# Softmax denominators in phase A: gathered by transfers and inverted once, instead of spread by TensorE and inverted four times

## The chip, the cores and the metric

One core of one Trainium2 chip runs the kernel. The time is device microseconds of one launch. The unit names are those of the profile: PE is TensorE (PEld its weight loads), DVE VectorE, ACT ScalarE, POOL GpSimd, SP SyncE, which here only issues transfers.

## What is computed

Four layers on x of shape (8, 512, 128): softmax attention (phase A), a mixture of 64 experts with 3 per token (B), linear attention (C), the experts again (D). Only phase A's softmax is touched:

```
scores = einsum('bqhd,bkhd->bhqk', q, k) / sqrt(8)      # 16 heads of width 8
scores = where(causal, -inf, scores)
attn = softmax(scores, axis=-1)                         # exp, divided by a sum over keys
out = einsum('bhqk,bkhd->bqhd', attn, v).reshape(B, S, 128)
x = x + out @ Wo.T
```

## The kernel before

The program is written out by hand, one instruction stream per engine, with semaphores between them. Phase A runs `a_body` eleven times (it=0 to 10), a pipeline over the eight batches. In iteration `it` batch a=it is projected (normalise, transpose, q, rotated q, k, rotated k, v), batch b=it-1 has its query-major scores computed for the row maxima, batch c=it-2 its key-major scores, exponentials and products with v, and batch d=it-3 is finished: the denominators, the division, Wo, the residual, a second normalisation and the routing of its tokens to experts. So it=3 to 7 have all four stages; it=8 lacks a; it=9 lacks a and b and does two head groups at a time; it=10 has d alone.

An iteration has 40 units, u=0 to 39. In each unit PE computes one bank of key-major and one of query-major scores (L1487, side by side); ACT takes the exponential of the first (L958, `probs`); DVE takes the maximum of the second (L1212, `bmax`). Two banks circulate between PE and ACT, three between PE and DVE: PE may write unit u's query-major scores when the maximum of u-3 is taken. Smaller steps are hung on the units: `A_ORDER` (L96) names, for each step of PE, the unit behind whose scores it comes and the stage (0 to 3 for a to d). All these steps share two PSUM banks alternately, each waiting for the reader of the one before it in the same bank (`claim`).

The products with v (L1538) of four heads at a time yield, for each head, 8 rows of output and beside them a row of denominators, in a bank of 4 x 32 partitions. ACT copies it to `o_s` (L907, printed as `shared`), one of four groups; the last group is copied at the end of the iteration. In the next iteration the finishing goes like this:

- u=0, step `den`: PE waits for the four copies and multiplies with the selection matrix `sel_d`, which spreads each head's denominator over its 8 output rows (L1500); ACT copies the bank to `den_s` (L901).
- u=1, 3, 5, 7: DVE inverts a quarter each, 128x128, into `rden` (L1205).
- u=10, step `out`: PE selects the outputs with `sel_o` (L1500). DVE multiplies them by `rden` into `attnT` (L1263).
- u=13, step `wo`: PE multiplies with Wo (L1449); DVE adds to `xres` (L1267) and takes statistics (L1146, L1150); POOL turns these into factors (L765 to L768); ACT normalises again at u=19 (L915), PE transposes at u=21.

SP goes through its transfers in program order, all in one queue. In each iteration they are: after the last scores of the iteration before, the second half of batch b's stacks (`load_stacks`, four loads of 192 KB into `qstk` and `kstk`); after step `mt1` (u=2) four transfers of maxima (`maxima_rows`, 4 KB each, needed from u=20); after POOL has split q and k their parts (`write_parts`); then maxima and stacks of the next. Two bulk items stand among them: at the end of it=2 eight loads of expert weights of 512 KB (`prefetch_weights`), at the end of it=3 nine writes of zeros of 768 KB (`zero_rows`). Behind phase A come more weights and the expert biases. DVE, ACT and PE too wait in order: what stands behind a waiting instruction on its engine waits with it.

Of the kernel before, what the change touches and what calls it, by code (L numbers as in the profile page):

```python
# [27 lines left out]
F32 = mybir.dt.float32  # L28
BF16 = mybir.dt.bfloat16
U32 = mybir.dt.uint32  # L30
ALU = mybir.AluOpType
# [3 lines left out]
P = 128  # L35
B, S, D = 8, 512, 128
# [21 lines left out]
QG = 4  # L58
# [27 lines left out]
def key_place(h, i):  # L86

    for k, bank_ in enumerate(KEY_BANKS):
        for hh, ii, at, cols in bank_:
# [5 lines left out]

A_ORDER = (("den", 0, 3), ("mt1", 2, 2), ("xt", 4, 0), ("q", 6, 0), ("qr", 8, 0), ("out", 10, 3), ("k", 12, 0),  # L96
           ("wo", 13, 3), ("kr", 15, 0), ("v", 17, 0), ("xt2", 21, 3), ("mt0", 23, 1), ("lg", 26, 3), ("pos", 33, 3))
A_FIRST = {"xt": -5, "q": -4, "qr": -3, "k": -2, "kr": -1, "v": 1}
# [84 lines left out]
def static(it, n):  # L183

    return isinstance(it, int) and it == n
# [46 lines left out]
def build(nc, x, Wq, Wk, Wv, Wo, Wqk, bqk, bWv, bv, Wn, bn, bWo, bo, gate_w, gate_b, w1, b1, w2, b2,  # L232
          cosT, sinT, out):
    ctx = ExitStack()
    with ctx:
        def sb(name, shape, dt=F32):
            return ctx.enter_context(nc.sbuf_tensor(name, shape, dt))
# [11 lines left out]


        ident = sb("ident", [P, P])
        ident_b = sb("ident_b", [P, P], BF16)
# [54 lines left out]
        sel_o = sb("sel_o", [P, 32])  # L307
        sel_d = sb("sel_d", [P, 32])
        bmax = sb("bmax", [P, BANKS * 4])
# [8 lines left out]
        b2_s = shared[:, 0:PAIRS * D].rearrange("p (q d) -> p q d", d=D)  # L318
        den_s = sb("den_s", [P, S])
        rden = sb("rden", [P, S])  # L320
        attnT = sb("attnT", [P, S])
# [79 lines left out]
        def sems(n, *names):  # L401
            return {s: sem(f"{s}_{n}") for s in names}
# [3 lines left out]
                  "mt_full",  # L406
                  "mparts_ready", "mrows_loaded", "den_full", "den_read", "recip_ready", "out_full", "attn_ready")
        sc_ = sems("c", *both, "nexp_ready", "q_ready", "k_ready", "k_keep_ready", "kn_ready", "kvn_ready", "state_full",
                   "state_ready", "vext_cleared", "var_ready", "factors_ready", "ctx_full",
# [9 lines left out]
        def expert_sems(n):  # L419
# [21 lines left out]

        A_READERS = {"den": (sa["den_read"], 1, 1), "mt1": (sa["mparts_ready"], 2, 2), "xt": (sa["xnT_ready"], 1, 1),
                     "q": (sa["rope_ready"], 4, 1), "qr": (sa["rope_ready"], 4, 2), "out": (sa["attn_ready"], 1, 1),
# [8 lines left out]
        BLOCK_DMAS = 1  # L452
        MROW_DMAS = 4
        STACK_DMAS = 4
        PART_DMAS = len(Q_PARTS)
# [6 lines left out]
        LN1_READY, SPLIT_EARLY, LN1_SECOND_READY, LN1_REST_READY = 1, 2, 3, 4  # L462
        WEIGHTS_READY, LATE_READY = 1, 3

# [28 lines left out]
        def _(sp):  # L493
# [79 lines left out]
            def maxima_rows(b, par, half, parts_of=None):  # L573

                sp.wait_ge(sa["mparts_ready"], b * 2 + half + 1)
                for u in range(2):
                    for part in range(2):
                        if (u, part) == (1, 1) and parts_of is not None:
# [4 lines left out]
                                     mparts[at:at + QG, :]).then_inc(sa["mrows_loaded"], 16)  # L583

            def a_body(it, par, on):
                a, b, c = it, it - 1, it - 2
                if on[1]:
                    wait(sp, sa["score_full"], (b - 1) * BANKS)
                    load_stacks(sa, 1 - par, 1)
                if on[2]:  # L590
                    maxima_rows(c, par, 1)
                if on[0]:
                    write_parts(sa, a, par, 0)
                    write_parts(sa, a, par, 1)
# [73 lines left out]
        def _(pool):  # L668
            link = Chain(pool, pool_chain)

            def select(t, pattern, op, fill, base=0, cm=1):
                link(nc.gpsimd.affine_select(out=t, in_=t, pattern=pattern, compare_op=op, fill=fill, base=base,
                                             channel_multiplier=cm))
# [38 lines left out]
            def routing_constants():  # L712
# [3 lines left out]
                nc.gpsimd.memset(sel_o[:, :], 0.0)  # L716
                nc.gpsimd.memset(sel_d[:, :], 0.0)
                nc.gpsimd.iota(token_no[:, :], pattern=[[K * P, NT]], base=-int(FAR), channel_multiplier=K,
# [15 lines left out]
                select(before[:, :], [[1, P]], ALU.is_gt, 0.0, cm=-1)  # L734
                for t, base in ((sel_o, 0), (sel_d, -DH)):
                    select(t[:, :].rearrange("p (j d) -> p j d", d=DH), [[-32, QG], [-1, DH]], ALU.not_equal, 1.0,
                           base=base)
                fence().then_inc(consts_ready, 1)
# [152 lines left out]
        def _(act):  # L891
# [47 lines left out]
            def a_body(it, par, on):  # L939
                a, b, c, d = it, it - 1, it - 2, it - 3  # L940
                steps = a_steps(it)
                for u in a_units(it):
                    g, j = key_unit(it, u)
                    key_only = static(it, B + 1)
                    if on[2]:
                        act.wait_ge(sa["score_full"], c * BANKS + u + 1)
# [130 lines left out]

            act.wait_ge(weights_ready, LATE_READY)
            act.wait_ge(sc_["k_keep_ready"], 1)
            over_batches(4, c_body)  # L1080
# [9 lines left out]
        def _(dve):  # L1090
# [139 lines left out]
            def a_body(it, par, on):  # L1230
                a, b, c, d = it, it - 1, it - 2, it - 3
                rope_slots = [u for u, (name, _) in a_steps(it).items() if name in ("q", "qr", "k", "kr")]
                for u in a_units(it):
                    if u == 0 and on[2]:
                        join_maxima(c, 1)
                    if u == BANKS // 2 and on[1]:
                        join_maxima(b, 0)
                    if u in (1, 3, 5, 7) and on[3]:
                        reciprocals(d, u // 2)
                    if u in rope_slots and on[0]:  # L1240
# [15 lines left out]
                    if u == 0 and static(it, 3):  # L1256
                        dve.wait_ge(consts_ready, ROUTING_READY)
                        dve.wait_ge(consts_dma, (CONST_DMAS + BIAS_DMAS) * 16)
                    if u == 10 and on[3]:
                        dve.wait_ge(sa["out_full"], d + 1)  # L1260
                        dve.wait_ge(sa["recip_ready"], (d + 1) * 4)
                        wait(dve, sa["wo_full"], d)
                        tt(attnT[:, :], a_bank["out"], rden[:, :], ALU.mult).then_inc(sa["attn_ready"], 1)  # L1263
                    if u == 13 and on[3]:
                        dve.wait_ge(sa["wo_full"], d + 1)
                        xt = xres[:, bass.ds(d * TB, TB), :]
                        tt(xt, tiles(a_bank["wo"]), xt, ALU.add).then_inc(sa["residual_ready"], 1)  # L1267
                        dve.wait_ge(sa["residual_ready"], d + 1)
                        statistics(0, ra, d * TB, d).then_inc(ra["var_ready"], 1)
# [60 lines left out]
            def add_rows(n, b, rows_, k):  # L1330
# [10 lines left out]
                k_keep[:, :], same_head[:, :].rearrange("p (j r d) -> p j r d", j=QG, d=DH)[:, :, :, 0], AX.X, ALU.add))  # L1341
            tt(k_bias[:, :], k_keep[:, :], bq_s[:, 1:2].to_broadcast([P, QG]), ALU.mult).then_inc(sc_["k_keep_ready"], 1)

# [81 lines left out]
        def _(pe):  # L1425
# [85 lines left out]
            def a_body(it, par, on):  # L1511
# [68 lines left out]
                for u in a_units(it):  # L1580
# [243 lines left out]
```

## Time and profile before

| what | us |
|---|---|
| median of three runs | 1020.41 (1018.85 to 1025.65) |
| profiled execution, its time | 1018.28 |
| profiled execution, its span | 1016.5 |
| phase A, first token load of phase B | 474 |
| one iteration, it=4 to 7 | 47.6 |

Busy over the span: PE 71%, DVE 65%, POOL 47%, ACT 43%. A row of a timeline gives start, duration, engine, line, operation, tiles and count, and in square brackets the idle time ahead of it with what ended it. Where two instructions of one engine overlap, the next starts before the first one's printed end.

### The profile page before, as it was taken

How to read it: one execution, taken by the hardware profiler on the slowest of the kernel's cores; microseconds unless marked ns; L12 is line 12 of the kernel's file. 1: busy time of each engine (PE TensorE's matmuls, PEld its weight loads, DVE VectorE, ACT ScalarE, POOL GpSimd, SP SyncE). 2: the span in 40 equal slices, each digit the busy share in tenths (PEclk: the TensorE clock that was granted, in tenths of full speed). 3: DMA queues.
4: the chain of work that ended last, by engine and by line, in shares of the span. 5: the costliest groups of instructions: out<-in, count | busy, mean ns of one | idle time of the engine just before them, and what ended most of it. 6: DMA issues, size and time to landing. Idle time of an engine off the chain costs nothing.

```text
span 1016.5 us, 22189 instructions
## 1 busy us (share of the span) xinstructions
PE 726.0 (71%) x8244; PEld 424.9 (42%) x8244; DVE 664.5 (65%) x1776; ACT 438.6 (43%) x906; POOL 475.2 (47%) x670
## 2 busy tenths in 40 slices
PE   3459988787989887622998837887888751598850
PEld 1234444444444443310554515655556631255430
DVE  5687898989889886440333336799999762133337
ACT  1116666666666665710433413443433221244336
POOL 7734142737465644336333410256666666233335
PEclk9759999999989897955999958999988875799985
DMA  8525856422241400271899471111110037299937
GB/s 308 157 50 107 233 163 244 121 68 85 64 101 39 106 7 5 100 152 24 293 354 328 161 251 41 33 53 55 45 42 9 7 104 150 96 338 346 329 114 266
DMA packets 111161, 141.06 MB, mean 139 GB/s; under 512 B 19609, under 2 KB 71804, under 8 KB 110800
## 3 DMA queue, kind: packets, MB, share of 16 engines
q1 hardware_dynamic: 102864, 131.50, 42.0%
q0 software_dynamic: 8192, 8.15, 2.7%
q8 instruction: 67, 1.10, 0.4%
q14 instruction: 38, 0.31, 0.1%
HBM read 105.13 MB, written 43.25 MB: 146 GB/s over the span
## 4 chain that ended last, share of the span: by engine, by line
DVE 31%; PE 28%; DMA 15%; issue 12%; POOL 7%; ACT 6%; POOLq 0%; SPq 0%; ACTq 0%; DVEq 0%
DMA expert_out<-probs,out_row 13%; DVE bmax L1212 7%; PE bank L1487 6%; PE bank L1538 5%; PE bank L1445 4%; DVE xres L1334 3%; POOL bucket L789 3%; PE bank L1449 3%; ACT xn L915 3%; DVE qstk L1348 2%; PE bank L1734 2%; DVE probs L1348 2%; PE bank L1684 2%; DVE st L1146 2%; PE bank L1500 1%
## 5 line engine op out<-in xcount | busy, mean ns | idle before, releaser
L958 ACT ACTIVATE probs<-bank 128x512 f32<-128x512 f32 x300 | 171.1, 595 | 121.1 <-PE bank L1487 120.7
L789 POOL DMA_INDIRECT bucket<-xn,slot_u x192 | 193.8, 1010 | 61.2 <-issue 61.2
L1212 DVE TENSOR_REDUCE bmax<-bank 128x4 f32<-128x512 f32 x320 | 200.8, 676 | 14.5 <-PE bank L1487 13.9
L1487 PE MATMUL bank<-qstk,kstk 50*128 50x512 bf16 (+3 forms) x512 | 116.4, 311 | 47.3 <-DVE bmax L1212 33.3
L1487 PE MATMUL bank<-kstk,qstk 48*128 48x512 bf16 (+3 forms) x512 | 120.0, 324 | 15.5 <-DVE bmax L1212 15.5
L759 POOL TENSOR_TENSOR pool_scratch<-minus_half 128x1 bf16<-128x1 f32 x98 | 19.5, 200 | 218.1 <-DVE probs L1315 110.6
L1487 PEld LDWEIGHTS bank<-qstk,kstk 50*128 50x128 bf16 x512 | 34.0, 95 | 136.0 <-DVE bmax L1212 89.2
L1538 PE MATMUL bank<-probs,vext 128*32 128x512 f32 (+1 forms) x960 | 86.9, 463 | 0.1
L1315 DVE TENSOR_TENSOR probs<-bank,shared 128x128 f32<-128x128 f32 x64 | 18.6, 291 | 103.8 <-DMA expert_out<-probs,out_row 93.0
L1024 ACT ACTIVATE probs<-probs 128x512 f32<-128x512 f32 x64 | 40.3, 630 | 97.5 <-DVE probs L1306 97.3
L808 POOL DMA_INDIRECT expert_out<-probs,out_row x64 | 63.5, 993 | 35.5 <-issue 35.5
L1440 PE MATMUL bank<-ident,xn 128*128 128x128 f32 x128 | 23.9, 317 | 65.8 <-ACT xn L915 65.5
L915 ACT ACTIVATE xn<-xres,smean,spow 128x128 f32<-128x128 f32 x96 | 39.5, 488 | 65.9 <-POOL smean L768 65.9
L1306 DVE TENSOR_TENSOR probs<-bank,b_s 128x512 f32<-128x512 f32 x64 | 44.0, 688 | 35.5 <-PE bank L1692 34.1
L1487 PE MATMUL bank<-mask_q,near_q 64*128 64x128 bf16 (+1 forms) x320 | 65.4, 219 | 0.0
L1487 PE MATMUL bank<-mask_q,far_q 64*128 64x128 bf16 (+1 forms) x320 | 64.1, 215 | 0.0
L1487 PE MATMUL bank<-mask_k,near_k 64*128 64x128 bf16 (+1 forms) x320 | 63.8, 212 | 0.0
L1487 PE MATMUL bank<-mask_k,far_k 64*128 64x128 bf16 (+1 forms) x320 | 62.5, 208 | 0.0
L1677 PE MATMUL bank<-ident,xb_s 128*128 128x128 f32 x64 | 21.4, 341 | 54.7 <-DMA xb_s<-bucket 54.4
L907 ACT ACTIVATE shared<-bank 128x512 f32<-128x512 f32 x64 | 37.8, 595 | 48.8 <-PE bank L1719 41.7
L1692 PEld LDWEIGHTS bank<-ident,probs 128*128 128x128 f32 x256 | 35.9, 209 | 52.3 <-issue 52.3
L745 POOL TENSOR_TENSOR parts_qs<-rope_q 128x512 bf16<-128x512 f32 x8 | 10.2, 1276 | 86.9 <-DVE rope_q L1245 86.9
(230 smaller groups left out, 1846.2 us busy)
## 6 DMA issues: line engine op xcount, KB each, us to landing
w_own<-L_ffn_w SPq DMA_DIRECT2D x64, 512.0 KB, 5.3
qstk<-L_ffn_w SPq DMA_DIRECT2D x32, 512.0 KB, 5.7
kstk<-L_ffn_w SPq DMA_DIRECT2D x32, 512.0 KB, 5.6
shared<-expert_out SPq DMA_DIRECT2D x13, 768.0 KB, 4.5
expert_out<-shared SPq DMA_DIRECT2D x9, 768.0 KB, 9.8
qstk<-parts_q SPq DMA_DIRECT2D x32, 192.0 KB, 4.0
kstk<-parts_k SPq DMA_DIRECT2D x32, 192.0 KB, 5.0
bucket<-probs SPq DMA_DIRECT2D x2, 2112.0 KB, 14.1
```

Source lines behind the costliest of these rows:

```text
L789: nc.gpsimd.indirect_dma_start(bucket[:, :], bass.IndirectOffsetOnAxis(ap=slot_u[dp][:, j:j + 1], axis=0), xn2[dp][:, j // K, :], None, bo ...
L808: nc.gpsimd.indirect_dma_start(y_d[:, :], bass.IndirectOffsetOnAxis(ap=out_row[:, at:at + 1], axis=0), y_s[:, 1 - par, :], None, bounds_ch ...
L907: nc.scalar.activation(o_s[:, g, :], src, ACT.Copy).then_inc(s["o_copied"], 1)
L915: last = nc.scalar.activation(dst[:, t, 0:D], flat(xres[:, bass.ds(tile0 + t, 1), :]), ACT.Identity, scale=factor(t), bias=offset(t))
L958: nc.scalar.activation(prob_bank(it, g, j), bank[:, score_bank(it, u)[0], :], ACT.Exp, scale=SCALE) \
L1024: nc.scalar.activation(hact[:, par, :, :, :], hpre[:, par, :, :, :], ACT.Gelu) \
L1212: nc.vector.tensor_reduce(bmax[:, at:at + 4], tiles(bank[:, max_bank(it, k)[0], :]), AX.X, ALU.max) \
L1306: tt(hpre[:, par, :, :, :].rearrange("p a c n -> p (a c) n"), bank[:, 6 + par, :].rearrange("p (a n) -> p a n", n=CAP), b1_s[:, bass.ds(q ...
L1348: tt(masked_pair(QG * z + j).rearrange("p b (t n) -> p (b t) n", n=P), SC[:, 2 * z:2 * z + 2, :].rearrange("p b (t n) -> p (b t) n", n=P), ...
L1445: mm(dst, w, xnT[:, :], start=True, stop=True).then_inc(s["proj_full"], 1)
L1487: return mm(*operands[n], start=(n == 0), stop=(n == len(operands) - 1), skip_group_check=True)
L1538: last = mm(dst[32 * j:32 * j + 32, P * i:S], vext[par][:, i, QG * g + j, :], prob_bank(it, g, k)[:, at:at + S - P * i], start=(i == 0), s ...
```

## The change

PE's step `den`, ACT's copy to `den_s` and the four reciprocals go, and `sel_d` with them. In their place SP gathers the four groups' denominator rows out of `o_s` (each 4 rows of 512 numbers) into `den_c`, 128 partitions of 64 numbers, 32 partitions per transfer. DVE inverts this once, at u=6. SP stores the result in a DRAM tensor of 128x64, waits for it, and loads it back with each head's 512 numbers repeated over its 8 partitions. DVE's multiplication moves from u=10 to u=11 and waits for that load; `wo` moves from u=13 to u=14 on PE, its reader on DVE likewise. On SP the gather stands first in the iteration, the store and load behind `maxima_rows`. A semaphore of phase C is merged into another.

```
-A_ORDER = (("den", 0, 3), ("mt1", 2, 2), ("xt", 4, 0), ("q", 6, 0), ("qr", 8, 0), ("out", 10, 3), ("k", 12, 0),
-           ("wo", 13, 3), ("kr", 15, 0), ("v", 17, 0), ...
+A_ORDER = (("mt1", 2, 2), ("xt", 4, 0), ("q", 6, 0), ("qr", 8, 0), ("out", 10, 3), ("k", 12, 0),
+           ("wo", 14, 3), ("kr", 15, 0), ("v", 17, 0), ...
+        rden_d = nc.dram_tensor("reciprocals", (P, S // DH), F32, kind="Internal").ap()
-        sel_d = sb("sel_d", [P, 32])
+        den_c, rden_c = (den_s[:, n * S // DH:(n + 1) * S // DH] for n in range(2))
+        DEN_DMAS = GROUPS
 SP:
+            def gather_denominators(d):
+                sp.wait_ge(sa["o_copied"], (d + 1) * GROUPS)
+                for g in range(GROUPS):
+                    sp.dma_start(den_c[32 * g:32 * g + 32, :],
+                                 o_s[DH:P:32, g, :].rearrange("j (s n) -> j s n", s=DH)).then_inc(sa["den_gathered"], 16)
+            def spread_reciprocals(d):
+                sp.wait_ge(sa["recip_ready"], d + 1)
+                sp.dma_start(rden_d, rden_c).then_inc(sa["recip_stored"], 16)
+                sp.wait_ge(sa["recip_stored"], (d + 1) * 16)
+                sp.dma_start(rden[:, :], rden_d.rearrange("(h s) n -> h (s n)", s=DH).unsqueeze(1)
+                             .to_broadcast([H, DH, S])).then_inc(sa["recip_loaded"], 16)
             def a_body(it, par, on):
-                a, b, c = it, it - 1, it - 2
+                a, b, c, d = it, it - 1, it - 2, it - 3
+                if on[3]:
+                    gather_denominators(d)
                 if on[1]:
                     wait(sp, sa["score_full"], (b - 1) * BANKS)
                     load_stacks(sa, 1 - par, 1)
                 if on[2]:
                     maxima_rows(c, par, 1)
+                if on[3]:
+                    spread_reciprocals(d)
 ACT:
+                    if u == GROUP_BANKS + 3 and on[2]:
+                        wait(act, sa["den_gathered"], c * DEN_DMAS * 16)
-                    if name == "den":
-                        wait(act, sa["recip_ready"], d * 4)
-                        evacuate(den_s[:, :], a_bank["den"], sa["den_full"], d + 1, sa["den_read"])
 DVE:
-            def reciprocals(d, n):
-                if n == 0:
-                    dve.wait_ge(sa["den_read"], d + 1)
-                at = slice(n * P, (n + 1) * P)
-                nc.vector.reciprocal(rden[:, at], den_s[:, at]).then_inc(sa["recip_ready"], 1)
+            def reciprocals(d):
+                dve.wait_ge(sa["den_gathered"], (d + 1) * DEN_DMAS * 16)
+                nc.vector.reciprocal(rden_c, den_c).then_inc(sa["recip_ready"], 1)
-                    if u in (1, 3, 5, 7) and on[3]:
-                        reciprocals(d, u // 2)
+                    if u == 6 and on[3]:
+                        reciprocals(d)
-                    if u == 10 and on[3]:
+                    if u == 11 and on[3]:
                         dve.wait_ge(sa["out_full"], d + 1)
-                        dve.wait_ge(sa["recip_ready"], (d + 1) * 4)
+                        dve.wait_ge(sa["recip_loaded"], (d + 1) * 16)
-                    if u == 13 and on[3]:
+                    if u == 14 and on[3]:
                         dve.wait_ge(sa["wo_full"], d + 1)
 PE:
-                        if name == "den":
+                        if name == "out":
                             pe.wait_ge(sa["o_copied"], (d + 1) * GROUPS)
-                        if name == "den":
-                            select_heads(dst, sel_d, sa["den_full"])
```

## Rows read from the trace of the kernel before

**Rows 1.** The page: its head, and the chain's shares by engine.
```profile
span 1016.5 us, 22189 instructions
...
DVE 31%; PE 28%; DMA 15%; issue 12%; POOL 7%; ACT 6%; POOLq 0%; SPq 0%; ACTq 0%; DVEq 0%
```
**Rows 2.** Busy time by stretch, it=5: length, each engine, PE clock, DMA share, GB/s.
```profile
207.50:255.10 47.60, 39.11 (x494) 20.29 (x494) 42.80 (x103) 30.15 (x60) 27.22 (x34) 1.00 0.30 79
```
**Rows 3.** The tile rden: duration in ns (min/median/max), first and last start.
```profile
L1205 DVE RECIPROCAL rden<-den_s x32: 894/942/953, 114.7 to 431.3; 128x128 f32<-128x128 f32 x32
```
**Rows 4.** Timeline of PE, it=5: den; u=3; u=4; u=13; wo.
```profile
207.52 1.07 PE L1500 MATMUL bank<-shared,sel_d 128*32 128x512 f32 x8 [0.21 <-ACT shared L907]
...
210.59 0.37 PE L1487 MATMUL bank<-qstk,kstk 50*128 50x512 bf16 x1 [0.97 <-ACT probs L958]
...
211.54 0.23 PE L1487 MATMUL bank<-qstk,kstk 50*128 50x128 bf16 x1 [0.45 <-DVE bmax L1212]
...
222.58 0.39 PE L1487 MATMUL bank<-qstk,kstk 50*128 50x512 bf16 x1
...
223.01 1.16 PE L1449 MATMUL bank<-wT,attnT 128*128 128x128 f32 x8
```
**Rows 5.** Timeline of ACT, start of it=5, and den_s in it=9.
```profile
206.87 0.60 ACT L907 ACTIVATE shared<-bank 128x512 f32<-128x512 f32 x1 [0.87 <-PE bank L1538]
...
209.38 0.58 ACT L901 ACTIVATE den_s<-bank 128x512 f32<-128x512 f32 x1
209.85 1.08 ACT L958 ACTIVATE probs<-bank 128x512 f32<-128x512 f32 x2
...
211.28 0.57 ACT L958 ACTIVATE probs<-bank 128x512 f32<-128x512 f32 x1
...
395.85 0.60 ACT L901 ACTIVATE den_s<-bank 128x512 f32<-128x512 f32 x1 [0.76 <-PE bank L1500]
```
**Rows 6.** Timeline of DVE, it=5: the first reciprocal.
```profile
209.99 0.95 DVE L1205 RECIPROCAL rden<-den_s 128x128 f32<-128x128 f32 x1 [1.61 <-ACT den_s L901]
```
**Rows 7.** Timeline of SP (issues): weights' end, clearings, it=5's stack loads and maxima.
```profile
109.42 2.11 SPq L537 DMA_DIRECT2D w_own<-L_ffn_w  x1
...
145.42 9.77 SPq L526 DMA_DIRECT2D expert_out<-shared  x9
...
206.23 0.94 SPq L570 DMA_DIRECT2D kstk<-parts_k  x2
211.40 2.43 SPq L582 DMA_DIRECT2D qstk<-mbuf  x4
```
**Rows 8.** Transfers: KB each, median us from issue to landing; the first within 112:130.
```profile
qstk<-parts_q SPq DMA_DIRECT2D x2, 192.0 KB, 10.9
...
expert_out<-probs,out_row POOLq DMA_INDIRECT x64, 5.1
xres<-L_attn_a_x SPq DMA_DIRECT2D x1, 256.0 KB, 2.6
...
xn<-L_attn_a_Wq SPq DMA_DIRECT2D x1, 64.0 KB, 2.3
```
**Rows 9.** Busy time by stretch in it=3 and it=4; DMA share and GB/s stand last.
```profile
120.00:125.00 5.00, 5.00 (x58) 2.08 (x59) 4.69 (x9) 2.28 (x4) 1.25 (x2) 1.00 0.96 159
...
165.00:170.00 5.00, 5.00 (x50) 2.14 (x50) 4.88 (x8) 2.79 (x6) 0.00 (x0) 1.00 0.73 192
```
**Rows 10.** Timeline of PE: it=8's u=15, and wo in it=9.
```profile
364.79 0.22 PE L1487 MATMUL bank<-qstk,kstk 50*128 50x128 bf16 x1
...
405.59 1.16 PE L1449 MATMUL bank<-wT,attnT 128*128 128x128 f32 x8
```
**Rows 11.** Timelines of ACT, DVE and POOL in it=10: copies, end of statistics, factors.
```profile
425.82 1.08 ACT L907 ACTIVATE shared<-bank 128x512 f32<-128x512 f32 x2 [0.96 <-PE bank L1538]
...
436.94 0.37 DVE L1150 BATCH_NORM_AGGREGATE st<-st 128x2 f32<-128x6 f32 x4
...
440.73 0.22 POOL L765 TENSOR_TENSOR smean<-st,minus_one 128x4 f32<-128x4 f32 x1
```

More of the change, by code:

```diff
@@ L91, in key_place @@
                 return k, at
-A_ORDER = (("den", 0, 3), ("mt1", 2, 2), ("xt", 4, 0), ("q", 6, 0), ("qr", 8, 0), ("out", 10, 3), ("k", 12, 0),
-           ("wo", 13, 3), ("kr", 15, 0), ("v", 17, 0), ("xt2", 21, 3), ("mt0", 23, 1), ("lg", 26, 3), ("pos", 33, 3))
+A_ORDER = (("mt1", 2, 2), ("xt", 4, 0), ("q", 6, 0), ("qr", 8, 0), ("out", 10, 3), ("k", 12, 0),
+           ("wo", 14, 3), ("kr", 15, 0), ("v", 17, 0), ("xt2", 21, 3), ("mt0", 23, 1), ("lg", 26, 3), ("pos", 33, 3))
 A_FIRST = {"xt": -5, "q": -4, "qr": -3, "k": -2, "kr": -1, "v": 1}
@@ L406, in build @@
                   "mt_full",
-                  "mparts_ready", "mrows_loaded", "den_full", "den_read", "recip_ready", "out_full", "attn_ready")
-        sc_ = sems("c", *both, "nexp_ready", "q_ready", "k_ready", "k_keep_ready", "kn_ready", "kvn_ready", "state_full",
+                  "mparts_ready", "mrows_loaded", "den_gathered", "recip_ready", "recip_stored", "recip_loaded", "out_full", "attn_ready")
+        sc_ = sems("c", *both, "nexp_ready", "q_ready", "k_ready", "kn_ready", "kvn_ready", "state_full",
                    "state_ready", "vext_cleared", "var_ready", "factors_ready", "ctx_full",
@@ L439, in build @@
         y_v = y_d.rearrange("(n p k) d -> p n (k d)", p=P, k=K)
-        A_READERS = {"den": (sa["den_read"], 1, 1), "mt1": (sa["mparts_ready"], 2, 2), "xt": (sa["xnT_ready"], 1, 1),
+        A_READERS = {"mt1": (sa["mparts_ready"], 2, 2), "xt": (sa["xnT_ready"], 1, 1),
                      "q": (sa["rope_ready"], 4, 1), "qr": (sa["rope_ready"], 4, 2), "out": (sa["attn_ready"], 1, 1),
@@ L462, in build @@
         LN1_READY, SPLIT_EARLY, LN1_SECOND_READY, LN1_REST_READY = 1, 2, 3, 4
-        WEIGHTS_READY, LATE_READY = 1, 3
+        WEIGHTS_READY, LATE_READY, KEEP_READY = 1, 3, 4
         spare_banks = [flat(t)[:, n * S:(n + 1) * S] for t in yrows for n in range(TB * K * D // S)] \
@@ L716, in routing_constants @@
                 nc.gpsimd.memset(sel_o[:, :], 0.0)
-                nc.gpsimd.memset(sel_d[:, :], 0.0)
                 nc.gpsimd.iota(token_no[:, :], pattern=[[K * P, NT]], base=-int(FAR), channel_multiplier=K,
@@ L734, in routing_constants @@
                 select(before[:, :], [[1, P]], ALU.is_gt, 0.0, cm=-1)
-                for t, base in ((sel_o, 0), (sel_d, -DH)):
-                    select(t[:, :].rearrange("p (j d) -> p j d", d=DH), [[-32, QG], [-1, DH]], ALU.not_equal, 1.0,
-                           base=base)
+                select(sel_o[:, :].rearrange("p (j d) -> p j d", d=DH), [[-32, QG], [-1, DH]], ALU.not_equal, 1.0)
                 fence().then_inc(consts_ready, 1)
@@ L1076, in c_body @@
                     take_heads(c, QG - 1)
-            act.wait_ge(weights_ready, LATE_READY)
-            act.wait_ge(sc_["k_keep_ready"], 1)
+            act.wait_ge(weights_ready, KEEP_READY)
             over_batches(4, c_body)
@@ L1341, in _ @@
                 k_keep[:, :], same_head[:, :].rearrange("p (j r d) -> p j r d", j=QG, d=DH)[:, :, :, 0], AX.X, ALU.add))
-            tt(k_bias[:, :], k_keep[:, :], bq_s[:, 1:2].to_broadcast([P, QG]), ALU.mult).then_inc(sc_["k_keep_ready"], 1)
+            tt(k_bias[:, :], k_keep[:, :], bq_s[:, 1:2].to_broadcast([P, QG]), ALU.mult).then_inc(weights_ready, 1)
             def mask_scores(c, j):
```

## The prediction

> **What bounds the kernel now.** I read the page first, then the tiles that the change touches, then the timelines of each engine over one iteration, then transfers. The page's chain is split almost evenly between DVE and PE [rows 1], so neither alone sets phase A. The table of stretches says that DVE is busy 42.8 of the 47.6 us of a steady iteration [rows 2], and the row of the tile says what goes: 32 reciprocals of 0.94 us, four per batch [rows 3]. That tempts one to book 3.8 us per iteration. The timelines say otherwise. An iteration's u=0 to 9 on PE is shown for it=5 (five iterations, it=3 to 7, have this pattern; all eight from it=3 to 10 finish a batch). Behind the copy of the last product, ACT works without a gap from 206.87 to 211.85 [rows 5]: copy, exp, four normalisations, den_s, two exps, the maxima, an exp. PE waits 0.97 us for it before u=3 and 0.45 us before u=4 for a bmax that stood behind the first reciprocal [rows 4]; that reciprocal itself waited 1.61 us for den_s [rows 6]. After u=4 no gap of PE to u=17 is charged to DVE. The other three reciprocals are hidden behind PE.
>
> **What goes, per steady iteration.** PE's den matmuls take 1.07 us [rows 4], but they stand where PE waits for ACT anyway. Taking den_s out brings every later exp on ACT forward by 0.48 us (a 0.58 us copy whose successor starts 0.47 later [rows 5]). So u=3 comes 0.48 earlier. u=4 then follows exp 2 and no longer the reciprocal: another 0.45 to 0.5. From there PE is the bound, and everything follows 0.95 us earlier. The upper bound is all PE idle and the den matmuls, 0.97 + 0.45 + 1.07 = 2.5 us; the lower is nothing. I take 0.95, since ACT's contiguous 5 us stands next in line. DVE's saved 3.77 - 0.5 us (one reciprocal of half the columns, about half of 0.94 us) is worth nothing beyond this: PE covers it. If PE did not, it would be the first rival. Dropping sel_d, one more dram tensor and the merged weights_ready semaphore sit outside any tight stretch: nothing. Without den the banks keep their partners (the chain den, xt, qr only loses its head): nothing. wo at u=14 instead of u=13 swaps it with one unit's scores, 0.43 us [rows 4], and the order of PE's work is otherwise kept; ACT's second normalisation waits for u=19 anyway: nothing.
>
> **What is added: one chain of three transfers.** SP issues four gathers once the last product is copied; DVE inverts at u=6; SP stores, waits, loads; DVE multiplies at u=11. No row shows these transfers. The nearest for the small ones, a 64 KB load on an empty queue, lands in 2.3 us, a 256 KB load in 2.6 [rows 8]. The far end for a store in small pieces to DRAM is the scattered row write, 5.1 us [rows 8]; its queue is POOL's and is shared with the weights, so I take the near end, 2.3, and keep 5.1 for the range. On SP an issue costs 0.44 to 0.6 us (four maxima rows 2.43 [rows 7]).
> For it=5 the copy ends at 207.47 [rows 5]. Gathers issue to 209.3, the last lands at about 211.2. The stack loads, whose issue ended at 207.17 [rows 7], move behind the gathers, to 211.2; they are wanted at u=20, so that is free. The maxima rows follow at their old time, to 213.83 [rows 7]. DVE reaches u=6 at about 212.7 (u=5 on PE starts at 212.57 - 0.95, plus 0.43 of scores and 0.64 for their maximum), so the inverse is ready at 213.3: SP, not DVE, is late by half a microsecond. Store 213.8 to 216.1; load to 218.8: 11.3 us behind the copy. Without stack loads and maxima rows in its way the same chain takes 9.3.
> When is it wanted? u=14 must not wait for the maximum of u=11, which stands behind the multiplication. Before, u=13 starts at 222.58 and its scores take 0.43 [rows 4]; without wo between, u=14 would start at 223.01, and 0.95 earlier by the gain, 222.06. Minus 0.69 and 0.64 us of DVE, the multiplication must start by 220.7. Margin 1.9 us: it=5, 6 and 7 keep 0.95 each, **-2.9 us**.
>
> **Where the queue is not empty.** All SP's transfers share one queue. In it=3 the first 4 MB of expert weights were issued up to 111.5 [rows 7], and a stack load issued then lands after 10.9 us [rows 8]. From 120 to 125 the queue moves 159 GB/s [rows 9], 0.8 MB, which is the four stack loads of 192 KB: so the weights end near 120. The gathers, issued from 112.2, land at about 121.2, where DVE wants them at 117.4; the inverse is ready at 121.8; the store sits behind the stack loads and lands at about 126.3, the load at 129.0. The latest harmless start is 220.7 - 95.3 = 125.4. So 3.6 late, less the 0.95: **+2.6 us**. Behind DVE's waits stand its maxima, and PE behind those. In it=4 the nine clearings issued from 145.42 [rows 7] run to about 165.4 (0.96 MB follow in the next five microseconds, [rows 9]). The gathers land at 166.6, DVE is then 1.5 late, which the three-deep ring of maxima takes; the load lands at 173.0, against 173.05. I book half of the gain, **-0.5**.
> it=8 has no projections, so u=11 is reached some 2.8 us sooner, but the copy ends at 350.6, the load lands at 361.9, u=14 waits for it, and u=15 comes at 364.8 as before [rows 10]: **0**. In it=9 ACT gains 1.3 us without den_s (0.76 of waiting and some 0.5 of copy [rows 5]); there is no stack load, the load lands at 403.9, and wo, which was at 405.59 [rows 10], can start up to 0.9 sooner: **-0.5**.
> it=10 has nothing but this chain. The copies end at 426.9 [rows 11]; gathers to 430.6, inverse 431.2, store 433.6, load 436.2, then 0.7 + 2.0 + 2.3 us for multiplication, wo and statistics: 441.4. Before they were done at 437.31, yet POOL took them only at 440.73, since it was scattering batch 6 [rows 11]. So only 0.7 of the 4.1 us counts: **+0.7**. The weights and biases that SP issued meanwhile go 11 us later, still before the tokens at 474.
> Sum: 2.6 - 0.5 - 2.9 + 0 - 0.5 + 0.7 = -0.6 us on the profiled execution's 1018.3 (span 1016.5 [rows 1] and 1.8 around it), which is 2.1 under the median of 1020.4. So about 1020 for the median: no change. What is saved in the steady iterations is given back at both ends.
> The Trainium skill ("DMA: Bandwidth & Descriptors", Anatomy of one DMA) has a fixed cost of about 2.0 us per transfer plus its bytes. By an estimate from it, in place of the 2.3 and 2.6 us of [rows 8], the chain would be about 1 us shorter, worth some 1 us in it=3 and 0.7 in it=10, and the sum would be near -2.5 us.
>
> **Rivals.** *DVE is the bound after all*: it is busy nine tenths of an iteration [rows 2], and each of eight batches gives back 3.77 - 0.5 = 3.3 us: -26 us, 994. Against it stands that PE idles only 1.4 us in the stretch of the reciprocals [rows 4]. Half of it would already be 1007.
> *The chain is hidden everywhere*: gathers and store slip past the weights and clearings, and all eight batches gain 0.95: -7.6 us, 1013. The 10.9 us row [rows 8] speaks against it.
> *The transfers land late* (the other side): the store takes 5.1 us as the scattered row write does, 2.8 more. it=3, 4, 8, 9 and 10 have no margin and pay it in full (2.3 in it=9, 13.5 together), it=5 to 7 pay 0.9 each: +16.2 - 0.6, median 1036. It decides from about 2.1 us more per chain (4.9 x 2.1 + 3 x 0.2 = 10.9). Speaking for it: two of three legs move 256-byte pieces, SP's issues might cost more than 0.45 us, and each leg's delay adds up.
> The Trainium skill ("DMA: Bandwidth & Descriptors", Specifications) wants at least 512 bytes a piece, since smaller ones are read, modified and written; that is a rule against this change, and no row here times such a transfer.
>
> **How the numbers follow.** Forecast 0.47; hidden everywhere 0.18; late 0.23; DVE-bound 0.12. About 1% (10.2 us) is what a measurement here can tell from none. The forecast and "hidden" lie within it: same 0.65. DVE-bound is faster, 0.12; late is slower, 0.23. The range takes in "hidden" and reaches to the late case, 1011 to 1036; the forecast's own is 1015 to 1026 (bounds of 0 to 2.5 us on the steady gain, a microsecond either way on a chain).
>
> **What would show it.** Steady period near 46.7 instead of 47.6 us; den_gathered awaited by DVE some 4 us in it=3 and little elsewhere; the multiplication waiting for a transfer for 3 to 4 us in it=3, 2 to 3 in it=8 and in it=10 with ACT and PE idle, and not in it=5 to 7; POOL reaching the last factors 0.7 us later relative to its scatter. If the steady iterations show that wait too, the late case is at hand; if the period falls by 2 us or more, DVE was the bound.

## The result, and the profile after

| | before | after |
|---|---|---|
| median of four runs each (us) | 1021.5 (1018.85 to 1025.65) | 1035.8 (1034.71 to 1040.75) |
| profiled span | 1016.5 | 1033.0 |
| phase A, to the first token load of phase B | 474.1 | 484.0 |
| B, C, D and the end | 542.5 | 549.0 |

The changed kernel is slower, by a ratio of 1.0152 [1.0117, 1.0188]. I had forecast no change, 1020. The time lies just inside the upper edge of my range, 1036, where the rival of the late transfers stands. Of the 16.5 us of span, 9.9 lie in phase A and 6.6 behind it.

The page of the changed kernel, its head and the chain's shares, against [rows 1]:
```profile
span 1033.0 us, 22067 instructions
...
DVE 33%; PE 25%; DMA 19%; issue 10%; POOL 6%; ACT 4%; SPq 3%; POOLq 0%; DVEq 0%; ACTq 0%
```
Transfers took 4 points more of a longer chain. What waited for them on DVE shows in the waits from 84 to 480 us (us in total, times, longest):
```profile
DVE attnT L1277 <- DMA rden<-reciprocals: 22.6, 7, 5.6
...
DVE den_s L1219 <- DMA den_s<-shared: 15.1, 4, 5.6
```
Seven of the eight multiplications waited for the loaded reciprocals; I had expected waits in it=3, 8 and 10, and a trace of one in it=4. A stretch of the table below runs from one `mt1` (u=2) to the next, it=3 to 8, and the last from it=9's `mt1` to the first token load. Columns as in [rows 2]. In the kernel before these stretches last 47.64, 47.64, 47.72, 47.71, 47.71, 43.67 and 78.01 us, with a PE clock of 0.96, 1.00, 1.00, 0.93, 0.93, 0.92 and 0.71. In the changed kernel:
```profile
113.63:164.07 50.44, 41.98 (x492) 21.57 (x487) 40.41 (x100) 29.63 (x59) 14.13 (x16) 0.90 0.65 216
164.07:212.37 48.30, 41.00 (x492) 21.15 (x487) 40.66 (x100) 29.81 (x59) 28.04 (x33) 0.93 0.41 127
212.37:261.79 49.42, 42.10 (x492) 22.13 (x487) 40.52 (x100) 30.04 (x59) 27.30 (x33) 0.90 0.33 83
261.79:308.40 46.61, 39.40 (x492) 20.67 (x487) 40.62 (x100) 29.57 (x59) 27.26 (x33) 0.96 0.33 84
308.40:355.46 47.06, 38.18 (x492) 20.12 (x487) 40.62 (x100) 29.54 (x58) 27.89 (x36) 1.00 0.33 81
355.46:401.86 46.40, 36.76 (x465) 19.79 (x461) 35.84 (x94) 26.49 (x51) 17.50 (x27) 0.85 0.14 29
401.86:483.95 82.09, 34.14 (x348) 18.91 (x348) 22.97 (x99) 28.80 (x59) 39.07 (x50) 0.64 0.37 88
```
The differences: it=3 +2.8, it=4 +0.7, it=5 +1.7, it=6 -1.1, it=7 -0.7, it=8 +2.7, the rest +4.1; the first of them starts 0.3 earlier. DVE's busy time fell by 2.2 to 2.5 us in each full iteration (3.3 predicted), but only it=6 and 7 became shorter. it=5 is the odd one: it is 1.7 longer, and its multiplication did not wait for a transfer. The multiplications of it=5, 6 and 8 in the timeline of DVE:
```profile
225.99 0.69 DVE L1277 TENSOR_TENSOR attnT<-bank,rden 128x512 f32<-128x512 f32 x1 [0.30 <-PE bank L1514]
...
273.87 0.69 DVE L1277 TENSOR_TENSOR attnT<-bank,rden 128x512 f32<-128x512 f32 x1 [1.55 <-DMA rden<-reciprocals]
...
367.93 0.69 DVE L1277 TENSOR_TENSOR attnT<-bank,rden 128x512 f32<-128x512 f32 x1 [4.74 <-DMA rden<-reciprocals]
```
What it=5 has instead is in four stretches of 4 us behind its start (same columns; PE clock is the first of the last three):
```profile
208.00:212.00 4.00, 2.74 (x47) 1.46 (x48) 3.90 (x13) 1.95 (x5) 1.50 (x3) 1.00 0.11 30
212.00:216.00 4.00, 2.77 (x28) 2.02 (x29) 2.33 (x4) 3.91 (x9) 0.00 (x0) 0.72 0.30 73
216.00:220.00 4.00, 4.00 (x27) 1.38 (x26) 1.33 (x3) 1.30 (x3) 0.00 (x0) 0.50 0.95 144
220.00:224.00 4.00, 4.00 (x35) 1.76 (x39) 2.68 (x5) 2.00 (x4) 0.02 (x1) 0.93 0.24 70
```
From 216 to 220 PE is busy without a gap, but at a granted clock of 0.50, the 1.2 GHz level, while DVE has a third of its time to do. So there are two losses to account for, waits and clock, and only one of them was among my rivals.

### The profile page after: what moved, and what is told of

Read it like the earlier page. It is cut to its first block, busy times and chain, and to the rows that moved or that the text cites. A ratio compares the mean times of both kernels' runs of the same rounds, so it can differ in the third digit from the quotient of the medians.

```text
span 1033.0 us, 22067 instructions
## 1 busy us (share of the span) xinstructions
PE 738.5 (71%) x8180; PEld 433.8 (42%) x8180; DVE 645.9 (63%) x1752; ACT 435.6 (42%) x898; POOL 474.2 (46%) x668
## 4 chain that ended last, share of the span: by engine, by line
DVE 33%; PE 25%; DMA 19%; issue 10%; POOL 6%; ACT 4%; SPq 3%; POOLq 0%; DVEq 0%; ACTq 0%
DMA expert_out<-probs,out_row 12%; DVE bmax L1226 9%; PE bank L1501 4%; PE bank L1552 4%; PE bank L1459 3%; DVE xres L1348 3%; DVE qstk L1362 2%; PE bank L1463 2%; PE bank L1746 2%; POOL bucket L807 2%; PE bank L1696 2%; DMA rden<-reciprocals 2%; PE bank L1714 2%; ACT xn L933 2%; DVE st L1162 2%
## 5 line engine op out<-in xcount | busy, mean ns | idle before, releaser
L978 ACT ACTIVATE probs<-bank 128x512 f32<-128x512 f32 x300 | 170.8, 594 | 134.0 <-PE bank L1501 132.9
L1501 PE MATMUL bank<-qstk,kstk 50*128 50x512 bf16 (+3 forms) x512 | 120.1, 322 | 51.6 <-DVE bmax L1226 37.2
L1501 PE MATMUL bank<-kstk,qstk 48*128 48x512 bf16 (+3 forms) x512 | 123.1, 332 | 12.2 <-DVE bmax L1226 12.2
L1552 PE MATMUL bank<-probs,vext 128*32 128x512 f32 (+1 forms) x960 | 89.7, 475 | 0.0
L925 ACT ACTIVATE shared<-bank 128x512 f32<-128x512 f32 x64 | 37.7, 593 | 49.3 <-PE bank L1731 42.2
L1036 ACT ACTIVATE probs<-bank 128x512 f32<-128x512 f32 x64 | 38.0, 594 | 29.5 <-PE bank L1696 29.4
```

What stands on the lines that cost most here:

```text
L925: nc.scalar.activation(o_s[:, g, :], src, ACT.Copy).then_inc(s["o_copied"], 1)
L978: nc.scalar.activation(prob_bank(it, g, j), bank[:, score_bank(it, u)[0], :], ACT.Exp, scale=SCALE) \
L1036: nc.scalar.activation(hrow[:, 1 - par, :], bank[:, 2 + (1 - par), :], ACT.Copy) \
L1501: return mm(*operands[n], start=(n == 0), stop=(n == len(operands) - 1), skip_group_check=True)
L1552: last = mm(dst[32 * j:32 * j + 32, P * i:S], vext[par][:, i, QG * g + j, :], prob_bank(it, g, k)[:, at:at + S - P * i], start=(i == 0), s ...
```

## The experiments

Each ratio is to the kernel before on the same chip. The columns "A" and "rest" are of the profiled execution, in us.

| run | what | median | ratio | A | rest |
|---|---|---|---|---|---|
| before_again | before | 1021.26 | one time | 472.9 | 546.6 |
| after_again | after | 1041.28 | one time | 489.9 | 549.7 |
| e_free | no chain | 1027.79 | 1.0066 [1.0042, 1.0091] | 479.4 | 551.2 |
| e_fill | no chain, filler | 1017.5 | 0.9974 [0.9950, 0.9999] | 468.2 | 540.1 |
| e_bulk | bulk transfers behind the chain | 1037.49 | 1.0145 [1.0076, 1.0214] | 481.5 | 553.0 |
| e_both | early chain, bulk behind it | 1026.95 | 1.0056 [1.0024, 1.0088] | 474.9 | 547.8 |
| e_both_fill | the same, filler | 1019.47 | 0.9990 [0.9964, 1.0016] | 471.3 | 545.9 |
| after_fill | after, filler | 1032.42 | 1.0116 [1.0074, 1.0158] | 480.2 | 547.2 |
| e_hybrid | e_both_fill, old step in it=8 to 10 | 1020.11 | 0.9987 [0.9964, 1.0010] | 472.6 | 544.6 |
| e_layout | before, other addresses | 1023.4 | 1.0016 [0.9985, 1.0047] | 476.6 | 541.6 |

**Both kernels again.** Are the 6.6 us behind phase A the change's?

> The kernel before once more, to see what of the differences belongs to the execution and not to the kernel. In the two profiles the time from the first token load of phase B to the end of the span was 542.5 us before and 549.1 us after, though nothing in phases B to D was edited. Theory 'later phases drift by execution': this run gives 543 to 549 us there, and phase A (to the first token load) again 474 us within 1 us. Rival 'the new DRAM tensor and the shifted buffers slow phases B to D': this run gives 542 to 543 us. Of the clock: theory 'dips follow stalls' expects again about five stretches of lowered clock between 85 and 425 us (before: near 153, 296, 342, 387, 402).

> The changed kernel once more on the same chip as before_again. Theory 'late chain plus clock': phase A again near 484 us, with DVE's multiplication waiting for the load 1 to 5 us in seven of eight iterations and some eleven stretches of lowered clock. Theory 'drift': phases B to D within 3 us of before_again's on this chip. Rival 'memory placement': phases B to D 5 us or more above before_again's.

Phase A is longer by 17.0 us this time, the rest by 3.0. Within the kernel before the rest moves by 4.1 from profile to profile, so most of the 6.6 can't be told from that scatter, and the rival of 5 us or more did not come. Most of the time goes in phase A. There the changed kernel is 6 us above the 484 that I expected again: the clock was down behind the start of four of its iterations it=3 to 7, against two (it=4 and 5) in the first profile. The multiplication waited for the load in five or six iterations, not in seven.

**No chain at all.** (Line numbers of `mt1`, scores and products differ by a few from kernel to kernel.) The theory was that the transfers cost the time; the rival, that DVE had been the bound. Both say what remains when nothing is waited for. So e_free leaves out gather, inversion, store and load, and multiplies by a constant of 1/64 in place of the reciprocals.
```diff
-                if on[3]:
-                    gather_denominators(d)
...
-                if on[3]:
-                    spread_reciprocals(d)
...
+                nc.gpsimd.memset(rden[:, :], 0.015625)
...
-                        wait(act, sa["den_gathered"], c * DEN_DMAS * 16)
...
-                        dve.wait_ge(sa["recip_loaded"], (d + 1) * 16)
```


> The changed kernel without gather, inversion, store and load: the multiplication takes a constant of 1/64 in place of the reciprocals, so the division is left out of the computation and nothing waits for it. It shows what removing the den step, its copy and the four reciprocals is worth when the chain costs nothing. Theory 'PE and ACT bound': steady iterations 46.7 us (0.95 gained, five of them), it=8 about 2.5 less and it=9 about 1 to 1.3 less than before, so phase A 8 to 10 us below before, ratio 0.990 to 0.993. Rival 'DVE is the bound': 3.3 to 3.8 us per iteration, 26 to 30 us in all, ratio 0.971 to 0.975. Rival 'nothing to gain': ratio 1.000.

1.0066: slower than before, with less work on PE, ACT and DVE, none added on SP and no new wait. Neither theory allows that, nor does the rival that there is nothing to gain (1.000). The stretches of its iterations:
```profile
112.80:159.41 46.61, 40.42 (x492) 21.32 (x487) 40.00 (x99) 29.62 (x59) 14.14 (x16) 0.93 0.68 224
159.41:207.41 48.00, 39.42 (x492) 20.77 (x487) 40.36 (x99) 29.92 (x59) 27.99 (x33) 0.96 0.45 133
207.41:255.41 48.00, 39.35 (x492) 20.90 (x487) 40.09 (x99) 29.92 (x59) 27.32 (x33) 0.96 0.31 79
255.41:306.49 51.08, 43.72 (x492) 22.49 (x487) 40.57 (x99) 30.05 (x59) 27.26 (x33) 0.87 0.31 74
306.49:357.57 51.08, 43.75 (x491) 22.45 (x486) 40.19 (x99) 30.00 (x58) 27.87 (x36) 0.87 0.26 70
```
it=3 has the predicted gain (46.61), then the iterations grow to 51.08, at a PE clock of 0.87. That gave a third theory: the eight den matmuls in f32, 1.07 us at the head of each iteration [rows 4], had kept PE's clock up where it otherwise waits for ACT; without them the clock falls there, just ahead of the transposes, q and the first products, where PE has most to do.

**The bulk transfers.** This is the other half of the theory: in it=3 the chain is late because 4 MB of weights stand ahead of it in SP's queue.
```diff
                     spread_reciprocals(d)
+                if static(it, 3):
+                    prefetch_weights(eb)
+                if static(it, 4):
+                    sp.wait_ge(consts_ready, ROUTING_READY)
+                    for n in range(B + 1):
+                        zero_rows(n)
...
-                if static(it, 2):
-                    prefetch_weights(eb)
-                if static(it, 3):
-                    sp.wait_ge(consts_ready, ROUTING_READY)
-                    for n in range(B + 1):
-                        zero_rows(n)
```


> The changed kernel with the eight weight loads moved from the end of it=2 to behind the reciprocals' load in it=3, and the nine clearings from the end of it=3 to behind it in it=4, so that the gathers of these two iterations find an empty queue; nothing else. Theory 'full queue': it=3 falls from 50.4 us to about 46.7 to 47.2 and it=4 from 48.3 to about 47, and the multiplication starts about 13.3 us behind the copy there as in it=6; 4 to 5 us less than the change, ratio to before about 1.010. Rival 'chain alone': the chain is as late in it=3 and 4 with an empty queue, and nothing changes, 1.015.

In the timeline of DVE the inversion of it=3 no longer waits (4.12 us in the changed kernel), and the multiplication comes 3.6 us earlier than at 128.71:
```profile
117.31 0.54 DVE L1219 RECIPROCAL den_s<-den_s 128x64 f32<-128x64 f32 x1
...
125.14 0.69 DVE L1277 TENSOR_TENSOR attnT<-bank,rden 128x512 f32<-128x512 f32 x1 [1.54 <-DMA rden<-reciprocals]
```
it=3 took 46.6 in place of 50.4. So the queue is what was late in that iteration. But the whole gained nothing that can be measured, 1.0145 against 1.0152: it=4 to 8 took 48.1, 48.0, 49.6, 47.0 and 47.0, three of them (it=4 to 6) with a lowered clock behind their start, so the 4 to 5 us that I expected off the changed kernel are not seen.

**Filler matmuls.** The third theory predicts that work of no use brings the time back. e_free gets the den matmuls' shape again at u=0, with the selection matrix of the outputs, into a bank that is not read before it is written anew. PE waits for the four copies ahead of them, as `den` did:
```diff
+                    if u == 0 and on[2] and on[3]:
+                        pe.wait_ge(sa["o_copied"], (d + 1) * GROUPS)
+                        claim(A_ORDER, A_READERS, it, on, "mt1")
+                        select_heads(a_bank["mt1"], sel_o, None)
```


> The kernel with the free chain (division left out, a constant in place of the reciprocals), with the eight matmuls of the den step put back at u=0 as filler: same operands' shape, result never read. In the free-chain run the first half of an iteration (step mt1 to step mt0) took 25.0 us in it=3, 26.4 in it=4 and 5 and 27.9 in it=6 and 7, always with the granted clock at its lower level within the first 8 us behind the copy, where before it stays 25.1 with none; the second half fell from 22.5 to 21.6. Theory 'clock': the den matmuls filled PE where it waits for ACT, and without them PE's clock falls just ahead of its fullest stretch. Then the filler brings the first half back to 24.2 to 25.1 us in all five iterations without lowered clock there, and phase A ends 10 to 14 us before the free chain's 479, ratio to before 0.990 to 0.998. Rival 'the clock falls by chance or for another reason': phase A near 479 again, ratio 1.005 to 1.008.

0.9974, against 1.0066 without the filler. Its iterations:
```profile
114.60:161.19 46.59, 40.32 (x499) 21.21 (x495) 40.36 (x99) 29.66 (x59) 14.14 (x16) 0.96 0.73 239
161.19:207.77 46.58, 40.39 (x499) 20.86 (x495) 40.05 (x99) 29.63 (x59) 27.99 (x33) 0.96 0.45 131
207.77:254.39 46.62, 41.44 (x499) 21.55 (x495) 40.38 (x99) 29.63 (x59) 27.28 (x33) 0.93 0.32 81
254.39:301.00 46.61, 40.31 (x498) 21.18 (x495) 40.37 (x99) 29.65 (x59) 27.28 (x33) 0.96 0.31 76
301.00:347.60 46.60, 40.40 (x498) 20.79 (x494) 40.36 (x99) 28.52 (x56) 28.49 (x38) 0.96 0.31 76
```
All five take 46.6: a steady gain of 1.0 to 1.1 us (0.95 predicted), kept. Their mean clock is no better than that of e_free's it=4 (0.96, 48.00), and in the kernel before iterations of 0.93 and 1.00 last the same 47.7. What counts is where in the iteration the clock falls. Stretches of it=6 behind its start, first in e_free, then in e_fill:
```profile
256.00:260.00 4.00, 2.97 (x26) 2.07 (x26) 1.84 (x3) 3.38 (x8) 0.00 (x0) 0.62 0.35 58
260.00:264.00 4.00, 4.00 (x24) 1.21 (x20) 0.69 (x1) 1.36 (x3) 0.00 (x0) 0.53 0.02 4
```
```profile
255.00:259.00 4.00, 3.74 (x43) 2.11 (x44) 2.48 (x4) 3.22 (x8) 0.00 (x0) 1.00 0.21 35
259.00:263.00 4.00, 4.00 (x45) 1.64 (x45) 3.19 (x6) 2.03 (x4) 0.53 (x1) 1.00 0.01 3
```
And what the levels cost, in PE's timeline of the same place: transposes and first products, e_free, then e_fill:
```profile
258.42 1.11 PE L1446 MATMUL bank<-ident,xn 128*128 128x128 f32 x4
...
260.21 1.93 PE L1544 MATMUL bank<-probs,vext 128*32 128x512 f32 x8
```
```profile
256.19 0.66 PE L1446 MATMUL bank<-ident,xn 128*128 128x128 f32 x4
...
257.21 1.06 PE L1544 MATMUL bank<-probs,vext 128*32 128x512 f32 x8
```
In stretches of 1 us over it=3 to 7 of all twelve profiles, a fall that begins within 8 us behind `mt1` came in 16 of 25 iterations of the five that have neither den matmuls nor filler, and in 1 of 35 of the seven that have either. That one, it=3 of e_layout, has its den matmuls and took 49.3 in place of 47.6, so the fall costs time there whatever brought it. Falls late in an iteration come in both kinds.

What it is about the eight matmuls that holds the clock is not separated. Here is PE's longest pause between the last products and the transposes of it=6, in e_free, where the clock falls, then in e_fill:
```profile
257.03 0.58 PE L1493 MATMUL bank<-qstk,kstk 50*128 50x512 bf16 x1 [1.23 <-ACT probs L973]
```
```profile
255.26 0.37 PE L1493 MATMUL bank<-qstk,kstk 50*128 50x512 bf16 x1 [0.48 <-ACT probs L973]
```
The filler both adds work and shortens the pause; in the kernel before it is 0.97, with 0.45 behind it [rows 4]. The same pause of 1.23 stands at the head of e_free's it=3, where no fall came, so the pause alone does not decide.

e_fill is what the change would gain with a free chain and the clock held: 0.26%, some 2.7 us. Its profiled execution took 1010.04, the shortest of its ten, so its 468.2 and 540.1 are on the low side.

**Chain made early, with and without filler.** If these are the two causes, both losses can be mended in a kernel that leaves nothing out: store and load go ahead of the stack loads, the inversion to u=5, and the bulk behind the chain. The second has the filler too.
```diff
                 if on[3]:
                     gather_denominators(d)
+                if on[3]:
+                    spread_reciprocals(d)
...
-                    if u == 6 and on[3]:
+                    if u == 5 and on[3]:
                         reciprocals(d)
```


> As the run before, without the filler matmuls. Theory 'late chain plus clock': the chain waits are gone as with the free chain, the lowered clock at the start of iterations stays, so phase A is near the free chain's 479 us, ratio 1.005 to 1.009. Rival 'late chain alone': without the waits phase A is 464 to 468 us, as with the filler, ratio 0.990 to 0.997.

> The changed kernel, computing the reference, with three edits at once: store and load of the reciprocals ahead of the stack loads (inversion at u=5), weight loads and clearings behind the maxima rows of it=3 and it=4, and the filler matmuls at u=0. Theory 'late chain plus clock': the multiplication starts about 9 us behind the copy and waits for nothing in it=3 to 7, no lowered clock at the start of an iteration; phase A 466 to 470 us, ratio to before 0.991 to 0.999. Rival 'clock by chance': phase A 475 to 482, ratio 1.003 to 1.010.

1.0056 and 0.9990, in one comparison on one chip, where the two differ by the filler alone: it is worth 0.66%. (Their intervals, [1.0024, 1.0088] and [0.9964, 1.0016], don't touch.) With the filler, it=3 to 7 took 46.57 to 46.69 in all five; without, 49.38, 46.60, 46.68, 48.12 and 47.99. Phase A without filler took 474.9, 4 below the 479 expected; with it 471.3, above the 466 to 470 expected: at the end the chain still stands alone. In DVE's timeline it=5 waits for no transfer, it=8 hardly, it=9 still does:
```profile
218.16 0.69 DVE L1277 TENSOR_TENSOR attnT<-bank,rden 128x512 f32<-128x512 f32 x1 [0.30 <-PE bank L1514]
...
356.42 0.69 DVE L1277 TENSOR_TENSOR attnT<-bank,rden 128x512 f32<-128x512 f32 x1 [0.64 <-DMA rden<-reciprocals]
...
398.80 0.69 DVE L1277 TENSOR_TENSOR attnT<-bank,rden 128x512 f32<-128x512 f32 x1 [4.86 <-DMA rden<-reciprocals]
```

**The changed kernel with the filler alone.** This fills the fourth corner: chain free or late, filler or none.

> The changed kernel, computing the reference, with one edit: the eight matmuls of the den step back at u=0 as filler whose result is never read. It separates the two causes, since the chain of transfers stays as late as in the change. Theory 'late chain plus clock': the first halves of it=5 to 7 return to 24.3 to 24.6 us (in two profiles of the change 25.0 to 27.8), it=3 stays about 2 to 3 us and it=8 about 2 us above before by the waits for gather and load; phase A 475 to 478 us (change: 484 and 490), ratio to before 1.002 to 1.007. Rival 'the waits alone cost it': phase A 482 or more, ratio 1.012 or more. Of phases B to D: in all profiles without den step or filler they took 547.7 to 553 us, in all with either 540 to 547; if that goes with the filler and not with the draw, this run gives 547 or less.

1.0116 where I expected 1.002 to 1.007, and a phase A of 480.2 where I expected 475 to 478: nearer to the rival that the waits alone cost it (1.012). Its iterations took 49.69, 49.22, 47.23, 46.69, 46.62 and 46.51: late in it=3, 4 and 8, where the transfers are, and right in it=6 and 7; no fall came behind a start. DVE's timeline, inversion of it=3 and multiplication of it=8:
```profile
121.35 0.55 DVE L1219 RECIPROCAL den_s<-den_s 128x64 f32<-128x64 f32 x1 [3.33 <-DMA den_s<-shared]
...
365.62 0.69 DVE L1277 TENSOR_TENSOR attnT<-bank,rden 128x512 f32<-128x512 f32 x1 [3.96 <-DMA rden<-reciprocals]
```
With filler the late chain costs 1.0116 - 0.9974 = 1.4%, and 480.2 - 468.2 = 12.0 us of phase A. Without it, it costs 1.0152 - 1.0066 = 0.9%. The missing den matmuls cost 0.9% with the chain free and 0.4% with it late; that last difference is within the intervals. So of the changed kernel's 1.5% the late chain is the larger part. That the two losses overlap, since an iteration that waits for a transfer has less to lose to the clock, would fit these figures, but is not shown.

**Old step where there is no cover.** If it=8 to 10 are what keeps e_both_fill from a gain, the old den step there should bring one.

> A kernel that computes the reference and takes from each what the runs so far speak for: in it=3 to 7 the gathered chain, issued ahead of the stack loads, with the bulk transfers moved behind it and the filler; in it=8 to 10, where nothing hides the chain, the den step, its copy and the four reciprocals of before. Theory: 1.0 us less than before in each of five iterations, 0 in the last three, phase A 468 to 470 us, ratio to before 0.994 to 0.997. Rival 'the chain costs nothing in the tail either, once it is early': no better than the run with early chain, moved bulk and filler throughout, 0.998 to 1.001.

0.9987 [0.9964, 1.0010], not the 0.994 to 0.997 expected. The end did get shorter, from it=9's `mt1` 76.3 in place of 80.3, but it=8 went back to 45.9 from 43.0 (43.7 in the kernel before), with three falls of the clock in it, and it=4 and 5 took 47.8 and 48.1 with the clock down at their very end (203 to 208 and 251 to 255). The filler doesn't rule out a fall. No version that computes everything beats the kernel before by more than these runs can tell.

**Addresses.** The rest behind phase A took 547.2 to 553.0 in six profiles (both of after, e_free, e_bulk, e_both, after_fill) and 540.1 to 546.6 in the other six. After_fill had been expected at 547 or less if this goes with the filler; its 547.2 decides nothing. The change adds a tensor in DRAM and drops sel_d, so later buffers lie elsewhere. e_layout gives the kernel before such a tensor, written once, and puts sel_d behind all buffers.

> The kernel before with the changed kernel's memory: the extra DRAM tensor is there (written once at the start, never read), and sel_d stands at the end of the buffers so that all that follow it shift as in the changed kernel. Phases B to D took 542.5 and 546.6 us in two executions of before, 549 to 553 us in the four profiles of kernels without den. Theory 'clock and drift': B to D 542 to 547 us, ratio 1.000. Rival 'memory placement': B to D 549 us or more, ratio 1.004 to 1.007.

1.0016 and 541.6: addresses are not it. Why the rest of the kernel is some microseconds longer stays open.

## Why the prediction was wrong

- **The step that failed first**, of two, is what I said of PE's den matmuls: "they stand where PE waits for ACT anyway", so that their loss is worth nothing. As time on the path that is right: with the clock up an iteration gains 1.0 to 1.1. But they were also PE's load. Without them the clock fell behind the start of 16 of 25 iterations, and cost 3.6 us there in e_free's it=6 (from `mt1` to `mt0` 27.9, against 24.3 in e_fill's). No rival had it. I had read 1.00 in [rows 2] as a given rather than as a product of the work around it. The Trainium skill ("TensorE: Matmul & The Clock Gate", A second HAM failure mode: psum-queue depth-cycling) tells of such a case: TensorE pauses briefly between groups of matmuls as its banks go round, and the clock moves between its two levels. The trace agrees in that the pauses are brief: ahead of the fall in e_free's it=6 none was longer than 1.5 us. That the removal set the falls off is shown by the runs with and without filler, and the pair e_both and e_both_fill gives the price, 0.66%.
- **The second step, and the larger loss, is the chain's length**, a term of the sum that was mis-sized: 11.3 us behind the copy were predicted where stack loads and maxima rows stand in the way, 13.1, 13.6 and 13.5 measured in it=6, 7 and 8. In phase A the sum had 7.0 us for the chain (-0.6 against the -7.6 of a hidden one); measured with filler, it is 12.0 (after_fill against e_fill). SP's timeline in it=6:
```profile
260.80 2.29 SPq L591 DMA_DIRECT2D den_s<-shared  x4
...
265.09 2.51 SPq L584 DMA_DIRECT2D qstk<-mbuf  x4
267.64 0.44 SPq L597 DMA_DIRECT2D reciprocals<-den_s  x1
270.52 0.59 SPq L599 DMA_DIRECT2D rden<-reciprocals  x1
```
  A gather's issue takes 0.57 in place of 0.46, the store 2.9 (267.64 to 270.52) in place of 2.3, load to multiplication 3.35 (270.52 to 273.87) in place of 2.7. The margin of 1.9 us took most of it: it=6 waits 1.55 and keeps its gain, it=7 waits 2.0 and keeps 0.7. In it=10 nothing stands in the way: 9.1 measured against 9.3. In e_both, where the store goes ahead of the stack loads, it took 1.5 to 1.65 us in all eight iterations (but 2.5 and 3.0 in two of e_both_fill's, unexplained): so its pieces of 256 bytes are not what made it slow.
- **it=3, +2.6**: +2.8. The gathers landed at 122.07 for 121.2 predicted, the multiplication began at 128.71 for 129.0. e_bulk confirms the cause, the full queue. This term was right; it is +2.1 in after_fill, and +4.0 in after_again, with the clock down behind the start.
- **it=4, -0.5**: +0.7, and +2.6 over e_fill in after_fill. Gathers behind the clearings, then a chain that is 2 us longer than booked: DVE's waits of 1.71 at the inversion and 1.95 at the multiplication no longer fit.
- **it=5 to 7, -2.9**: -0.1 (+1.7, -1.1, -0.7). Step right, gain lost to the clock in it=5.
- **it=8, 0**: +2.7, and +2.8 in after_fill. I had the multiplication reached 2.8 us early and so free to wait; it waited 4.74, and PE behind it 4.25:
```profile
369.27 0.29 PE L1501 MATMUL bank<-qstk,kstk 50*128 50x128 bf16 x1 [4.25 <-DVE bmax L1226]
```
- **it=9 and 10, +0.2 together**: +4.1, in after_fill +1.8. it=10 itself was near: from the copies' end to the tokens 47.40 in place of 47.15, +0.25 for +0.7 predicted. (From 436.2 my three terms come to 441.2 and not 441.4, so the +0.7 should have been +0.5.) it=9 is the miss: the multiplication waited 5.64, and PE 2.80 for what follows it, with the clock down on top.
- **Phases B to D, 0**: +6.6 in the first pair of profiles, +3.0 in the second; open.
- **The rivals.** DVE as the bound (994) is out: e_fill takes nearly all of DVE's saving and gains 0.26%. "Hidden everywhere" (1013) is what e_fill came nearest to, 1017.5. "Late" has the right size, 1036, but half of its reason: no store took 5.1 us, the chain was 2 us longer, about the 2.1 from which I said it decides, and the clock and the unexplained 3.0 to 6.6 us behind phase A gave the rest. That it met the time is in part luck, and so is that the time still lies in my range.
- The Trainium skill's fixed cost of about 2.0 us a transfer ("DMA: Bandwidth & Descriptors", Anatomy of one DMA) is a fit to transfers issued by POOL, which I took over to SP's in my estimate. It would have made the chain shorter than I booked; measured it was longer, with 2.9 and 3.35 us for two legs.

## What to carry to other kernels

Before matmuls are taken from a pause of PE, look at the granted clock of the stretch behind it: work that costs no time on the path can be what keeps the clock up, and a few matmuls that nobody reads can show it in one run. A chain of transfers needs its length measured with the queue as full as it will be, and its place in a queue chosen: bulk behind it, not ahead. A gain of 1 us an iteration holds only where each iteration has the cover, so the first and the last must be costed by themselves.

## What the hardware showed unexpectedly

- A kernel with strictly less work and no new wait was 0.66% slower (e_free), and eight useless matmuls per iteration brought back 0.9% (e_fill, 0.9974 against 1.0066).
- The mean clock of an iteration tells little: 46.6 us at 0.93 and at 0.96 in e_fill, 48.0 at 0.96 in e_free. A fall that was over before the last 5 us of the iteration cost nothing (e_fill), one behind the start went with 1.4 us and more (e_free), one at the very end with 1.2 to 1.5 (e_hybrid).
- No long pause was needed for a fall: in e_free the clock fell in the stretch from 256 to 260 (0.62), and no pause of PE between 248 and 260 was longer than 1.5 us.
- The store of 32 KB took 2.9 to 3.4 us to the load's issue behind the stack loads and maxima rows (it=6 to 8), and 1.4 us in it=10 with nothing ahead of it; the load that spreads it to 256 KB took 3.25 to 3.5 us to its use in both.
